# Turning attention probabilities as float32r, after a copy of their bits by DMA

## What was changed

Each head's exponentials (two tiles, 128 x 2 x 256 float32) are copied by one DMA on the sync queue into a new tensor `probs_r` declared float32r, with source and destination both read as float32, so the bits stay as they are. TensorE waits for that copy and turns `probs_r` with a float32r identity into a PSUM bank viewed as float32r. The exponentials that refill a buffer wait for the copy of two units ago in place of the turn. The sync queue's program goes by unit instead of by graph. All engines' orders within a step are rewritten; in the masked layer ScalarE copies 4 of a graph's 12 turned heads (6 before) and VectorE 8 (6 before), in the other layer each copies 6 as before.

```diff
+        ident_r = sb("ident_r", [P, P], F32R)
...
+        probs_r = [sb(f"probs_r{n}", [P, PER_TILE, RT, NODES], F32R) for n in range(2)]
...
+            def move_probs(u, n):
+                if not live(u):
+                    return
+                sp.wait_ge(exp_made, heads_per * u + 2 * n + 2)
+                wait(sp, probs_moved[n], 16 * u)
+                if live(u - 2):
+                    wait_filled(sp, "t", u - 2, n)
+                sp.dma_start(probs_r[u % 2][:, n].bitcast(F32), probs[u % 2][:, n]).then_inc(probs_moved[n], 16)
...
+            for n in range(PER_TILE - 1):
+                move_probs(0, n)
             sp.wait_ge(w_split, mats)
             weights.load(sp, layer + 1)
-            for b in range(graphs):
-                if b + 2 < graphs:
-                    load_x(b + 2)
-                if b > 1 and not masked:
-                    store(b - 2)
-                if b + 2 < graphs:
-                    load_adj(b + 2)
-                if masked:
-                    if b > 0:
-                        store(b - 1)
-                        load_res(b)
-                elif b > 0:
+            for u in range(units + after):
+                b, g = u // CT, u % CT
+                if g == 0:
+                    if masked and 0 < b - 1 < graphs:
+                        store(b - 2)
+                        load_res(b - 1)
+                    if b + 2 < graphs:
+                        load_x(b + 2)
+                elif g == 1:
+                    if not masked and 0 < b - 1 < graphs:
+                        store(b - 2)
+                    if b + 2 < graphs:
+                        load_adj(b + 2)
+                elif not masked and 0 < b < graphs:
                     load_res(b)
-            wait_filled(sp, "ht", graphs - 1, 1)
-            sp.wait_ge(sbias_made, graphs)
-            handover.load_first(sp, layer + 1)
-            if not masked:
-                store(graphs - 2)
+                move_probs(u, 3)
+                for n in range(PER_TILE - 1):
+                    move_probs(u + 1, n)
+                if u == units - 2:
+                    wait_filled(sp, "ht", graphs - 1, 1)
+                    sp.wait_ge(sbias_made, graphs)
+                    handover.load_first(sp, layer + 1)
             store(graphs - 1)
...
-                if live(u - 2):
-                    wait_filled(act, "t", u - 2, n)
+                wait(act, probs_moved[n], 16 * (u - 1))
...
+            act.wait_ge(ident_made, 2)
+            nc.scalar.copy(ident_r[:], ident[:]).then_inc(ident_made, 1)
...
             def transpose_probs(u, n):
                 if not live(u):
                     return
-                pe.wait_ge(exp_made, heads_per * u + 2 * n + 2)
+                pe.wait_ge(probs_moved[n], 16 * (u + 1))
                 bank, full = wait_free(pe, "t", u, n)
                 for k in range(RT):
                     for t in range(RT):
                         at = (k * RT + t) * P
-                        done = nc.tensor.transpose(bank[:, at:at + P], probs[u % 2][:, n, t, k * P:(k + 1) * P],
-                                                   ident[:])
+                        done = nc.tensor.transpose(bank[:, at:at + P].bitcast(F32R),
+                                                   probs_r[u % 2][:, n, t, k * P:(k + 1) * P], ident_r[:])
                 done.then_inc(full, 1)
...
                 b, g = u // CT, u % CT
                 if masked:
                     if g == 0:
-                        transpose_probs(u - 1, 0)
                         transpose_h(b + 1)
-                        mix(u - 2)
-                        make_scores(u + 1)
-                        transpose_probs(u - 1, 1)
-                        project_qk(u + 2, 0)
-                        transpose_probs(u - 1, 2)
-                        transpose_probs(u - 1, 3)
-                        project_qk(u + 2, 1)
-                    elif g == 1:
-                        project_qk(u + 2, 0)
-                        transpose_probs(u - 1, 0)
-                        mix(u - 2)
-                        make_scores(u + 1)
-                        transpose_probs(u - 1, 1)
-                        project_v(b + 1, 0)
-                        transpose_probs(u - 1, 2)
-                        transpose_probs(u - 1, 3)
-                        turn_rows(b - 1, 0)
-                        project_qk(u + 2, 1)
-                        turn_rows(b - 1, 1)
-                    else:
                         transpose_probs(u - 1, 0)
                         mix(u - 2)
                         make_scores(u + 1)
                         transpose_probs(u - 1, 1)
                         project_qk(u + 2, 0)
                         transpose_probs(u - 1, 2)
+                        project_qk(u + 2, 1)
                         transpose_probs(u - 1, 3)
+                    elif g == 1:
+                        project_qk(u + 2, 0)
+                        transpose_probs(u - 1, 0)
+                        transpose_probs(u - 1, 1)
+                        mix(u - 2)
+                        make_scores(u + 1)
+                        transpose_probs(u - 1, 2)
+                        transpose_probs(u - 1, 3)
+                        project_v(b + 1, 0)
                         project_qk(u + 2, 1)
+                        turn_rows(b - 1, 0)
+                        turn_rows(b - 1, 1)
...
```

More of the change, by code:

```diff
@@ L804, in mha_layer @@
         exp_made = sem("exp_made")
+        probs_moved = [sem(f"probs_moved{n}") for n in range(PER_TILE)]
         inv_made = sem("inv_made")
@@ L835, in bank_fills @@
                     if g == 0:
-                        order += [("t", u - 1, 0), ("ht", b + 1, 0), ("ht", b + 1, 1), ("o", u - 2), ("t", u - 1, 1),
-                                  ("q", u + 2), ("t", u - 1, 2), ("t", u - 1, 3), ("k", u + 2)]
+                        order += [("ht", b + 1, 0), ("ht", b + 1, 1), ("t", u - 1, 0), ("o", u - 2), ("t", u - 1, 1),
+                                  ("q", u + 2), ("t", u - 1, 2), ("k", u + 2), ("t", u - 1, 3)]
                     elif g == 1:
-                        order += [("q", u + 2), ("t", u - 1, 0), ("o", u - 2), ("t", u - 1, 1), ("v", b + 1, 0),
-                                  ("t", u - 1, 2), ("t", u - 1, 3), ("turn", b - 1, 0), ("k", u + 2),
+                        order += [("q", u + 2), ("t", u - 1, 0), ("t", u - 1, 1), ("o", u - 2), ("t", u - 1, 2),
+                                  ("t", u - 1, 3), ("v", b + 1, 0), ("k", u + 2), ("turn", b - 1, 0),
                                   ("turn", b - 1, 1)]
                     else:
-                        order += [("t", u - 1, 0), ("o", u - 2), ("t", u - 1, 1), ("q", u + 2), ("t", u - 1, 2),
-                                  ("t", u - 1, 3), ("k", u + 2), ("v", b + 1, 1)]
+                        order += [("o", u - 2), ("t", u - 1, 0), ("t", u - 1, 1), ("q", u + 2), ("k", u + 2),
+                                  ("t", u - 1, 2), ("t", u - 1, 3), ("v", b + 1, 1)]
                 else:
                     if g == 0:
-                        order += [("t", u - 1, 0), ("ht", b + 1, 0), ("ht", b + 1, 1), ("o", u - 2), ("y", b - 2, 1),
-                                  ("t", u - 1, 1), ("t", u - 1, 2), ("q", u + 2), ("t", u - 1, 3), ("k", u + 2)]
+                        order += [("ht", b + 1, 0), ("ht", b + 1, 1), ("t", u - 1, 0), ("o", u - 2), ("t", u - 1, 1),
+                                  ("k", u + 2), ("t", u - 1, 2), ("y", b - 2, 1), ("t", u - 1, 3), ("q", u + 2)]
                     elif g == 1:
@@ L854, in bank_fills @@
                         order += [("q", u + 2), ("o", u - 2), ("t", u - 1, 0), ("y", b - 1, 0), ("t", u - 1, 1),
-                                  ("t", u - 1, 2), ("v", b + 1, 1), ("k", u + 2), ("t", u - 1, 3)]
+                                  ("t", u - 1, 2), ("v", b + 1, 1), ("t", u - 1, 3), ("k", u + 2)]
             return {use: (n % 4, n // 4) for n, use in enumerate(filter(exists, order))}
@@ L1112, in store_mix @@
                     wait(act, att_made, u - 2)
+                elif live(u - CT):
+                    wait_filled(act, "turn", u // CT - 1, 1)
                 nc.scalar.copy(att_t[:, u % CT], bank[:, 0:NODES]).then_inc(freed, 1)
@@ L1119, in spread_inv @@
                 if b > 0:
-                    wait_filled(act, "inv", b - 1, 2)
+                    for g in range(CT):
+                        wait_filled(act, "inv", b - 1, g)
                 nc.scalar.copy(inv_wide[:], inv[:].rearrange("p h t -> p t h").unsqueeze(3)
@@ L1150, in _ @@
                         split_ht(b + 1)
-                        store_pt(u - 1, 0)
                         exponentials(u, 3)
                         store_mix(u - 2)
+                        store_pt(u - 1, 0)
                         store_pt(u - 1, 1)
@@ L1156, in _ @@
                         exponentials(u + 1, 0)
-                        store_pt(u - 1, 2)
                         store_qk(u + 2, 1)
```

(87 more changed lines are left out.)

## The program it belongs to

```python
# h = relu(layernorm(x)); 12 heads of 32 features
q, k, v = _split_heads(h @ Wq + bq), _split_heads(h @ Wk + bk), _split_heads(h @ Wv + bv)
scores = jnp.einsum('bhqd,bhkd->bhqk', q, k) / jnp.sqrt(HD)        # L2: * 384 ** -0.5
scores = scores + beta * adj_e                                     # L2: + encoding_bias
scores = jnp.where(adj_e > 0, scores, -9e15)                       # L1 only
probs = jax.nn.softmax(scores, axis=-1)
out = jnp.einsum('bhqk,bhkd->bhqd', probs, v)                      # L2: then out @ Wo.T + bo
x = x + out
```

## Baseline

| | before |
|---|---|
| time, median of 3 runs | 3231.86 us (3231.54 to 3232.61) |
| profiled execution: its time / its span | 3233.47 us / 3231.6 us |
| mean granted TensorE clock | 0.985 |
| busy share PE / PEld / DVE / ACT / POOL | 96% / 89% / 73% / 63% / 64% |
| turns of the probabilities on TensorE: count, busy, mean of one | 3072, 432.1 us, 275 ns |
| exponentials on ScalarE: count, busy, mean of one | 1536, 767.2 us, 505 ns |
| DMA: moved, mean rate | 235.83 MB, 73 GB/s |

### One profiled run, no edit

How to read it: one execution, slowest core, us unless ns; L and a number is a source line. 1 busy time by engine, 2 the same in 40 slices (tenths; PEclk the granted TensorE clock), 3 DMA queues, 4 the chain that set the end, 5 groups by cost and what they waited for, 6 DMA issues and landing times. The chain is left out here.

```text
span 3231.6 us, 73779 instructions
## 1 busy us (share of the span) xinstructions
PE 3113.5 (96%) x24768; PEld 2869.6 (89%) x24768; DVE 2362.2 (73%) x7985; ACT 2026.7 (63%) x5841; POOL 2057.2 (64%) x2591
## 2 busy tenths in 40 slices
PE   7999997999999999799999999979999997999998
PEld 7999997888888887688888888869999997999998
DVE  6888886777777776577777777757777775777776
ACT  3444443988988988788888888854444443333332
POOL 4777776332323332688888888866777775666666
PEclk9999998999999999899999999989999998999999
DMA  3232222221212121212111111112222211222222
GB/s 117 93 97 90 90 90 73 82 71 57 74 55 73 55 73 49 87 55 60 59 60 55 55 55 58 53 56 78 66 66 70 74 62 62 95 95 94 91 90 79
DMA packets 175173, 235.83 MB, mean 73 GB/s; under 512 B 10704, under 2 KB 174800, under 8 KB 174800
## 3 DMA queue, kind: packets, MB, share of 16 engines
q1 hardware_dynamic: 174800, 231.12, 22.9%
HBM read 168.17 MB, written 62.91 MB: 72 GB/s over the span
## 5 line engine op out<-in xcount | busy, mean ns | idle before, releaser
L1095 ACT ACTIVATE l_probs<-l_neg_scores,l_neg_max 128x256 f32<-128x256 f32 x1536 | 767.2, 505 | 32.2 <-PE l_m_ps L1473 17.5
L1269 DVE CUSTOM_DVE_ANT_0 l_neg_scores<-l_s_ps,l_sbias 128x256 f32<-128x256 f32 x1536 | 562.0, 419 | 212.2 <-PE l_s_ps L1461 212.2
L1473 PE MATMUL l_m_ps<-l_ident,l_probs 128*128 128x128 f32 x3072 | 432.1, 275 | 1.1 <-ACT l_probs_t L1105 0.8
L1473 PEld LDWEIGHTS l_m_ps<-l_ident,l_probs 128*128 128x128 f32 x3072 | 347.8, 140 | 61.3 <-ACT l_probs L1095 32.3
L980 POOL TENSOR_TENSOR l_fold<-l_fold 128x512 f32<-128x512 f32 (+2 forms) x576 | 314.8, 547 | 45.2
L1279 DVE COPY l_probs_t<-l_m_ps 128x512 f32<-128x512 f32 x384 | 254.5, 684 | 67.1 <-PE l_m_ps L1473 67.0
L1095 ACT ACTIVATION_READ_ACCUMULATOR l_probs<-l_neg_scores,l_neg_max 128x1 f32 x1536 | 297.7, 194 | 0.0
L980 POOL TENSOR_TENSOR l_fold<-l_neg_scores 128x1024 f32<-128x1024 f32 x96 | 227.5, 2370 | 71.7 <-DVE l_neg_max L1269 71.3
L1105 ACT COPY l_probs_t<-l_m_ps 128x512 f32<-128x512 f32 x384 | 224.4, 585 | 43.3 <-PE l_m_ps L1473 42.5
L1437 PE MATMUL l_m_ps<-l_ht_hi,l_w_hi 128*128 128x256 f32 x1152 | 226.1, 305 | 2.8 <-DVE l_ht_lo L1245 2.8
L1461 PE MATMUL l_s_ps<-l_qk 32*128 32x256 f32 x3072 | 221.0, 402 | 4.6 <-DVE l_neg_max L1269 4.6
(11 more groups left out here) (270 smaller groups left out, 9088.0 us busy)
## 6 DMA issues: line engine op xcount, KB each, us to landing
graph_adj<-in_adj SPq DMA_DIRECT2D x160, 256.0 KB, 4.0
x<-graph_out SPq DMA_DIRECT2D x96, 384.0 KB, 2.8
graph_x<-x SPq DMA_DIRECT2D x96, 384.0 KB, 3.4
l_res<-x SPq DMA_DIRECT2D x64, 384.0 KB, 3.6
graph_x<-in_x SPq DMA_DIRECT2D x32, 384.0 KB, 4.6
l_res<-in_x SPq DMA_DIRECT2D x32, 384.0 KB, 3.9
h<-graph_out SPq DMA_DIRECT2D x32, 384.0 KB, 2.8
graph_h<-h SPq DMA_DIRECT2D x32, 384.0 KB, 4.3
```

Source lines behind the costliest of these rows:

```text
L1095: nc.scalar.activation(probs[u % 2][:, n, t], neg_scores[u % 2][:, n, t], ACT.Exp, bias=neg_max[b % 2][:, head, t:t + 1], scale=-1.0, accu ...
L1269: nc.vector.tensor_tensor_reduce(neg_scores[u % 2][:, n, t], s_ps[n][:, t], sbias[b % 2][:, t], -scale, LARGE, ALU.add, ALU.min, neg_max[b ...
L1473: done = nc.tensor.transpose(bank[:, at:at + P], probs[u % 2][:, n, t, k * P:(k + 1) * P], ident[:])
```

## Measured

The edit saved 1.8% of the run time.

The changed kernel takes 3175.64 us (median of 4 runs, 3170.44 to 3178.32) against 3232.24 us before; the ratio is 0.9823, with a 95% interval of 0.9806 to 0.984. That is some 57 us, a little over half of what the forecast had taken off. All of it lies in the two attention layers: the profiled executions are as long as before ahead of their first scores (564 us) and behind their last mix (1079 us).

What follows compares the result with a forecast made beforehand. TensorE was taken to bound both attention layers. Cheaper turns give 98 us, with shorter groups up to 120 us; ScalarE nearly full leaves 100 us off, hence 3131 us, range 3095 to 3215.

Steps and rivals of the forecast that it cites:

- TensorE sets the pace: In both attention layers TensorE is busy 160 of 160 us, so its savings shorten the time until ScalarE is full.
- A float32r turn takes about 67 ns: Each 128 column turn in the attention layers falls from 99 to about 67 ns, 98 us over 3072 turns.
- Up to 20 us more: On TensorE, the group behind a float32 turn takes 0.77 against 0.69 us, so up to 120 us in all may go.
- The copies fit and hide: Four 256 KB copies per unit bring the DMA engines to about 0.65; each lands in 4.0 us, hidden within a unit.
- waiting behind loads on that queue: Copies queued behind loads delay exponentials and turns by 0.3 us a unit, about 3290 us; slower overall was given 0.16.
- ScalarE nearly full: In the attention layers ScalarE rises to some 95% of the shorter span, leaving a little under all the gain: 100 us.

## Afterwards

### Why the prediction was right, and where its size was off

The main cause of the gain is the type of the turn. With copies, sync queue and orders of the new kernel but float32 turns, the kernel took 3237.05 us against 3232.95 us before; with float32r turns it took 3175.64 us, 61 us less. Nothing else in the change brings time; together the rest costs about 4 us.

- TensorE sets the pace, so what comes off it comes off the time: right. It was busy for 160 of 160 us in both layers before and after at a granted clock of 1.00, and of the 0.343 us that each unit lost, 0.318 (first layer) and 0.303 us (second) are the turns' own.
- A float32r turn takes about 67 ns, a saving of 32 ns on each of 3072 turns, 98 us: this is the step that missed. A turn fell from 103 to 108 ns in the mean of a layer to 84 to 88 ns, a saving of 19 to 20 ns, or 60 us in all. The estimate drew the line through float32r matmuls of 384 and 256 columns (173 and 120 ns) on to 128 columns. That line does not go on: made as ordinary float32r matmuls, turns of 128 columns and pieces of 64 columns both started 112 ns apart inside a group, so below 256 columns fewer columns bought next to nothing. Each has its own load of 128 weight columns, which would explain this, but no run varied that load. The turns by `nc.tensor.transpose` started 85 ns apart inside a group; what bounds them stays open. The time still fell inside the range of 3095 to 3215 us because the range was wide, not because this cost was right.
- Up to 20 us more, because the group behind a float32 turn is longer than a later one: hardly came. Three matmuls of 384 columns behind a float32r turn are as much longer as before (0.76 us against 0.69 us, 0.77 against 0.69 before). With the same orders and copies, a unit lost 0.05 us (first layer) and 0.02 us (second) outside its turns when these became float32r, some 7 us in all.
- The copies fit and hide: right in the steady units, not at the start. They took the DMA engines from 0.22 to 0.63 and from 0.19 to 0.56 and landed in 2.3 us in the median. One of 768 held TensorE up, for 2.86 us: the first unit's fourth, queued behind four loads, landed after 7.6 us. The forecast had named waiting behind loads on that queue as a danger for every unit; it came true for one copy. Without the copies (exponentials written straight as float32r) the kernel took 3174.77 us, and a unit 7.250 and 8.345 us against 7.249 and 8.345 with them.
- ScalarE nearly full would cost a little of the gain: it did not. It was busy for 141.72 and 140.04 us of 160. With the old orders and float32r turns it was busy for 149.41 us of 160 in the first layer, a unit was as short, and the kernel took 3178.96 us, ratio 0.9835 (0.982 to 0.985) against 0.9823 (0.9806 to 0.984) for the whole change.
- Losses outside the steady units: not foreseen. The steady units alone would give 66 us, 57 were measured. The start of the first attention layer lost 3.4 us, and the passage to the second, from the mix of the last unit but one to the next layer's first mix, lost 5.4 us. With float32 turns and the rest of the change they lost 4.2 and 3.7 us, so these losses belong to the rest. Which part of it causes them stays open: the passage took 47.9 us before and 53.3 us after, and neither leaving out the copies (51.2 us) nor the old orders (53.7 us) brought it back to 47.9, in one profiled execution of each.

The Trainium skill, TensorE: Matmul & The Clock Gate, section Back-to-back issue gap, puts a stream of weight load and matmul pairs at about 81 ns for each matmul of 128 columns, far over the 56 ns of a matmul by itself. The float32r turns, each with its own weight load, come close: 79 ns in a group of eight, 84 to 88 ns in the mean. By that figure the sum would have been (99 - 81) x 3072 = 55 us, an estimate from the page, near the 61 us that the type of the turn brought; both ends of that difference lie below the means measured, so some of the closeness is luck. The same page's section on LDWEIGHTS gives a load as its columns over 1.2 GHz, which makes 107 ns for 128 columns, an estimate. The 112 ns of ordinary float32r matmuls and the 109 ns of float32 turns are near it, while the float32r turns at 85 ns lie below it, and there the measurement decides.

### What to carry to other kernels

Where an engine is busy all the time in a stretch, the saving on its instructions comes out nearly one for one, so the cost of the new instruction is the number that matters. Take it from start to start in the timeline, from an instruction of the same kind and shape and from inside a group; here a line through larger shapes gave 67 ns for what took 85. A copy by DMA that gives a tensor another type cost no time in the steady units, with a unit of slack and the DMA engines at 0.63; only at the start of a layer, behind four loads on the same queue, did one copy hold TensorE up. A new schedule is worth testing by itself: here the old one was as fast.

### What the runs showed of the hardware that was not expected

- An ordinary float32r matmul with its own 128 column weight load hardly gets cheaper below 256 columns: from start to start 120 ns at 256, and inside a group 112 ns at 128 and 112 ns at 64. Turned by `nc.tensor.transpose`, a block of 128 columns takes 85 ns inside a group as float32r, less than the ordinary float32r matmul of the same shape, and 109 ns as float32.
- The time of a group divided by its count reads low. Eight float32 turns took 0.79 us, 99 ns each, though they start 109 ns apart: the last was followed after 28 ns. Eight float32r turns took 0.63 us, 79 ns each, at 85 ns apart: the second and third came after 60 and 63 ns.
- Copies within SBUF at a total DMA rate of 187 to 215 GB/s left the engines' own instructions unchanged: an exponential took 505 ns before, with the copies and without them, a read of the scores 419 ns before and 418 ns with and without them.
